# A 32-token local attention phase: scores one unit later, one more unit in flight, a new order of steps on every engine

### Which function is being tuned?

```python
def local_attention(q, k, v):          # window w = 32
    bq, bk, bv = blocks of 32 tokens
    bk2, bv2 = look(bk), look(bv)      # the block before and the own block: 64 keys
    sim = einsum('bhwie,bhwje->bhwij', bq, bk2) * QK_SCALE
    sim = where(mask, -max, sim)       # causal, and at most 32 tokens back
    attn = softmax(sim, -1)
    out = einsum('bhwij,bhwje->bhwie', attn, bv2)

def attn_layer(x, Wqkv, qs, ksc, Wo):
    q, k, v = split(x @ Wqkv, 3)       # 16 heads of 64
    q = l2norm(q) * qs
    k = l2norm(k) * ksc
    q = q * cos * scale + rotate_half(q) * sin * scale
    k = k * cos / scale + rotate_half(k) * sin / scale
    return local_attention(q, k, v) @ Wo
```

### Which lines change?

The scores of a unit are taken one iteration later than before, so the copies of q and k stand an iteration ahead of them; the steps behind the scores move with them, one more unit is in flight, and two waits are shifted to match. The step that copied q and k is split into two steps. On each of the four engines the order of the steps in an iteration is new; on VectorE the sum of squares now stands ahead of the rotary products.

```diff
--- before.py
+++ after.py
@@ -553,7 +553,7 @@
 
             done(pe, s.s_q_copied, n - 1)
             done(pe, s.s_k_copied, n - 1)
-            done(pe, s.s_output_added, n - 3)
+            done(pe, s.s_output_added, n - 4)
             for side, bank in ((0, p_qt), (1, p_kt)):
                 for c in range(4):
                     mm = nc.tensor.transpose(bank[:, c * P:(c + 1) * P], s.qkr[:, n % 2, side, c * P:(c + 1) * P], m.ident[:, :])
@@ -629,7 +629,7 @@
         def pe_project_out(pe, n):
             done(pe, s.s_output_copied, n)
 
-            done(pe, s.s_q_copied, min(n + 2, UNITS - 1))
+            done(pe, s.s_q_copied, min(n + 3, UNITS - 1))
             done(pe, s.s_output_added, n - 1)
             for c in range(4):
                 mm = nc.tensor.matmul(p_wo, att.wo[:, 4 * split(n)[1] + c, :], s.ot[:, c, :], start=c == 0, stop=True, skip_group_check=True)
@@ -668,12 +668,17 @@
             done(act, s.s_inverse, n - 1)
             nc.scalar.activation(s.y0[:, :], s.lnv[:, :], ACT.Exp, scale=-0.5, bias=8 * float(np.log(2.0))).then_inc(s.s_guess, 1)
 
-        def act_qk(act, n):
+        def act_q(act, n):
+            done(act, s.s_transposed, n)
+
+            done(act, s.s_scores, n - 1)
+            nc.scalar.activation(flat(s.qt[:, :, :]), p_qt, ACT.Copy).then_inc(s.s_q_copied, 1)
+
+        def act_k(act, n):
             tile, g = split(n)
             done(act, s.s_transposed, n)
 
             done(act, s.s_scores, n - 1)
-            nc.scalar.activation(flat(s.qt[:, :, :]), p_qt, ACT.Copy).then_inc(s.s_q_copied, 1)
             src = p_kt.rearrange("p (c i s t) -> p c i s t", c=4, i=2, s=2)
             for slot in range(2):
                 at = k_place(tile, g, slot)
@@ -830,48 +835,46 @@
 
             @block.tensor
             def _(pe):
-                for i in range(-1, UNITS + 3):
+                for i in range(-1, UNITS + 4):
+                    unit(pe_scores, pe, i - 2)
+                    unit(pe_transpose_weights, pe, i - 3)
                     unit(pe_qk, pe, i + 1)
-                    unit(pe_scores, pe, i - 1)
-                    unit(pe_project_out, pe, i - 3)
-                    unit(pe_transpose_weights, pe, i - 2)
+                    unit(pe_project_out, pe, i - 4)
+                    unit(pe_values, pe, i - 3)
                     unit(pe_v, pe, i)
-                    unit(pe_values, pe, i - 2)
                     unit(pe_transpose, pe, i)
 
             @block.scalar
             def _(act):
-                act_stage(act, 0)
-                act_stage(act, 2)
                 act.preload_act_table_set("natural_log_exp_and_others")
-                for i in range(-1, UNITS + 3):
-                    unit(act_weights, act, i - 3)
-                    unit(act_exp, act, i - 2)
-                    unit(act_out, act, i - 3)
-                    unit(act_qk, act, i - 1)
-                    unit(act_v, act, i - 1)
-                    if i > 0:
-                        unit(act_stage, act, i + 2)
-                    unit(act_guess, act, i)
-                    unit(act_squares, act, i + 1)
+                for i in range(-3, UNITS + 2):
+                    unit(act_v, act, i)
+                    unit(act_q, act, i)
+                    unit(act_stage, act, i + 3)
+                    unit(act_weights, act, i - 2)
+                    unit(act_k, act, i)
+                    unit(act_exp, act, i - 1)
+                    unit(act_squares, act, i + 2)
+                    unit(act_out, act, i - 2)
+                    unit(act_guess, act, i + 2)
 
             @block.vector
             def _(dve):
                 for i in range(-1, UNITS + 3):
+                    unit(dve_sums, dve, i + 1)
+                    unit(dve_rope, dve, i + 1)
                     unit(dve_maxima, dve, i - 1)
+                    unit(dve_weight_sums, dve, i - 1)
                     unit(dve_add, dve, i - 3)
-                    unit(dve_rope, dve, i + 1)
-                    unit(dve_sums, dve, i + 1)
-                    unit(dve_weight_sums, dve, i - 1)
 
             @block.gpsimd
             def _(pool):
                 for i in range(-1, UNITS + 2):
+                    unit(pool_rotate, pool, i)
+                    unit(pool_normalise, pool, i)
+                    unit(pool_clamp, pool, i + 1)
                     unit(pool_divide, pool, i - 2)
-                    unit(pool_newton, pool, i)
-                    unit(pool_normalise, pool, i)
-                    unit(pool_rotate, pool, i + 1)
-                    unit(pool_clamp, pool, i + 1)
+                    unit(pool_newton, pool, i + 1)
         m.phase_end()
```

### Where does the old version spend its time?

How to read it: one execution, slowest core, us unless ns; L and a number is a source line. 1 busy time by engine, 2 the same in 40 slices (tenths; PEclk the granted TensorE clock), 3 DMA queues, 4 the chain that set the end, 5 groups by cost and what they waited for, 6 DMA issues and landing times. The chain is left out here.

```text
span 5528.4 us, 198470 instructions
## 1 busy us (share of the span) xinstructions
PE 4928.1 (89%) x79698; PEld 3197.8 (58%) x79698; DVE 3654.9 (66%) x5907; ACT 3446.4 (62%) x7842; POOL 2985.0 (54%) x3701
## 2 busy tenths in 40 slices
PE   3888879998999889988999899988999868798898
PEld 1333356664666556664666566664666533575675
DVE  2777667764777467764777377755777344794893
ACT  3566757763777467764777377754777333673673
POOL 0000058872888268853888178854888000682880
PEclk7899999999999999999999899999999978999999
DMA  2100021110111011111111011110111000110111
GB/s 88 36 25 25 8 71 38 39 34 27 39 38 38 28 33 39 38 29 33 38 38 39 23 37 38 39 39 21 38 39 38 32 9 6 57 34 18 33 34 39
DMA packets 166644, 192.35 MB, mean 35 GB/s; under 512 B 49711, under 2 KB 119244, under 8 KB 164172
## 3 DMA queue, kind: packets, MB, share of 16 engines
q1 hardware_dynamic: 165708, 179.41, 12.1%
HBM read 44.87 MB, written 8.39 MB: 10 GB/s over the span
## 5 line engine op out<-in xcount | busy, mean ns | idle before, releaser
L790 POOL TENSOR_TENSOR arena<-arena 128x1024 f32<-128x1024 f32 x384 | 905.5, 2358 | 617.3 <-DVE arena L724 363.1
L708 ACT ACTIVATE arena<-psum 64x256 f32<-64x256 f32 x1536 | 580.3, 378 | 403.6 <-PE psum L626 390.3
L548 PE MATMUL psum<-arena 128*128 128x512 f32 x1536 | 747.9, 610 | 75.0 <-ACT arena L653 51.6
L796 POOL TENSOR_TENSOR arena<-arena,att_rinv 128x1024 f32<-128x1024 f32 x384 | 730.8, 1903 | 30.0
L439 POOL TENSOR_TENSOR arena<-arena,att_scale_qk 128x352 f32<-128x352 f32 x80 | 71.1, 928 | 1229.9 <-PEq L2125 595.6
L739 DVE TENSOR_REDUCE att_mx<-psum 128x8 f32<-128x512 f32 x384 | 265.4, 691 | 645.7 <-PE psum L589 645.7
L720 DVE TENSOR_TENSOR arena<-psum,arena 128x1024 f32<-128x1024 f32 x384 | 466.0, 1213 | 101.0 <-ACT arena L659 100.5
L626 PEld LDWEIGHTS psum<-arena 64*64 64x64 f32 x24576 | 399.5, 136 | 157.9 <-issue 157.7
L724 DVE TENSOR_TENSOR arena<-psum,arena 128x512 f32<-128x512 f32 x768 | 489.8, 678 | 0.0
L342 PE MATMUL psum<-hn,ffn_w 128*114 (+3 forms) x972 | 450.8, 615 | 32.0 <-ACT L360 32.0
L635 PE MATMUL psum<-arena 128*128 128x128 f32 x3072 | 459.9, 294 | 19.9 <-ACT arena L708 19.9
(11 more groups left out here) (207 smaller groups left out, 10443.2 us busy)
## 6 DMA issues: line engine op xcount, KB each, us to landing
arena<-arena SPq DMA_DIRECT2D x768, 64.0 KB
arena<-arena SPq DMA_DIRECT2D x1536, 32.0 KB
arena<-arena SPq DMA_DIRECT2D x128, 128.0 KB, 2.3
arena<-parts SPq DMA_DIRECT2D x384, 32.0 KB
arena<-in_L_wqkv SPq DMA_DIRECT2D x7, 1536.0 KB, 7.3
xres<-xa SPq DMA_DIRECT2D x32, 256.0 KB, 2.3
parts<-arena SPq DMA_DIRECT2D x16, 384.0 KB, 2.9
arena<-in_L_wo SPq DMA_DIRECT2D x7, 512.0 KB, 7.2
```

The costliest lines, as they stand in the source:

```text
L548: mm = nc.tensor.matmul(ps[:, side, :], s.h[:, tile % NT, :], att.wqkv[:, at:at + GW], start=True, stop=True, skip_group_check=True)
L708: ins = nc.scalar.activation(dst, src, ACT.Copy)
L790: nc.gpsimd.tensor_tensor(flat(s.qkr[:, n % 2, :, :]), flat(s.cos[:, :, :]), flat(s.sin[:, :, :]), ALU.add).then_inc(s.s_rotated, 1)
L796: nc.gpsimd.tensor_tensor(qk, qk, s.rinv[:, :].unsqueeze(2).to_broadcast([P, 2 * GH, HD]), ALU.mult).then_inc(s.s_normalised, 1)
```

### What were the times without the change?

| what | value |
|---|---|
| median of 3 runs (lowest, highest) | 5531.16 us (5525.19, 5540.85) |
| the profiled execution: its own time, its span | 5530.2 us, 5528.4 us |
| mean granted TensorE clock, share of full speed | 0.944 |
| TensorE matmuls busy | 4928.1 us, 89% of the span |
| TensorE weight loads busy (they overlap matmuls) | 3197.8 us, 58% |
| VectorE busy | 3654.9 us, 66% |
| ScalarE busy | 3446.4 us, 62% |
| GpSimd busy | 2985.0 us, 54% |

### What was expected?

The prediction took TensorE's matmuls to bound the kernel where the change acts: 5531 us, less 50 us of removed waits, plus 4 us for filling and draining, gives 5485 us, between 5440 and 5535 us 8 times in 10.

### Faster or slower?

The kernel now needs 1.3% less time.

The kernel after takes 5456.46 us (median of 5 runs, 5452.60 to 5463.28), the kernel before 5530.73 us in the same comparison. The ratio is 0.9872, with a 95% interval of 0.9855 to 0.9890: 74 us or 1.3% faster.

A forecast was written before the change was run, and what follows sets the result against it.

The forecast's parts named there:

- TensorE binds: Where the change acts, TensorE's matmuls set the pace, busy 49.02 of 50 us against 42.09 us for GpSimd.
- the scores' wait for the copy of k: TensorE's scores wait for ScalarE's copy of k, up to 0.2 us a unit; the change should remove this wait.
- The size of that wait, 42 to 56 us: Waits of 2.2 in 150 us over 2876 us give 42 us; upper bound 56 us; 50 us was taken.
- The bound of 56 us: Most the change could gain: all of TensorE's idle time in the stretch, 0.98 of 50 us.
- The loop of projection, squares, sums and rotary products: Bank pair of q and k: 6.56 us and some handovers, said to fit the wanted period of about 7.35 us.
- the rival for a slower kernel: ScalarE's squares and VectorE's sums delayed, period 7.6 us, about 5570 us; chance of slower by over 0.3%: 0.13.
- Filling and draining, 4 us more in all: One more unit in flight makes filling and draining longer in six layers, some 4 us in all.

### Why was the prediction nearly right?

The time, 5456 us, lies inside the range of 5440 to 5535 us and 29 us under the forecast of 5485 us.

**TensorE binds, and the scores' wait for the copy of k is what goes: right, and it is the main cause.** Before, the scores of a unit stood at the end of a chain on ScalarE, four copies of the weighted values, then q, then k, 2.93 us without a gap. The change takes the scores a unit later than these copies, and in the steady units the wait is gone from the trace. It is shown from the other side, too. With the kernel before left in its old order and with no lag, but one of the four copies left out, the mask, the first step of the scores, started 1.80 us behind the projection instead of 2.04 us, and the kernel took 5447 us instead of 5529 us. With the lag and a second buffer for the transposed q, in the old order, the mask came after 1.80 us as well, but the kernel still took 5519 us: there TensorE waited 73.7 us for GpSimd's normalisation instead of 25.1 us before, and the stretches between the layers' steady units grew. In the kernel after, with its new orders, that wait is 14.6 us. So the wait that goes is the cause, and the new orders, taken together, keep the next wait from taking the gain back.

**The size of that wait, 42 to 56 us: too small by about half.** The prediction added up idle time of TensorE, and an upper bound was taken from it. The recorded ends of matmuls hide part of a wait: where nothing held it up, the mask started 0.07 us before the recorded end of the projection, so a start at that end, with no idle time shown, is already late. From start to start the projection and the mask were 2.04 us apart before and are 1.80 us apart with the chain shortened: 0.24 us a unit, 92 us in 384 units. With the kernel after and staging moved behind the squares, where TensorE shows no idle time in the steady units, a unit takes 7.21 us instead of 7.52 us, and the whole is 127 us below before. The bound of 56 us was no bound.

**The loop of projection, squares, sums and rotary products fits into the shorter unit: wrong in every second unit.** It was said to be 6.56 us with little to spare, and its binding was the rival for a slower kernel, with ScalarE's copies and the exponential ahead of the squares as the reason. That is what happened, but only where staging, the copy of the next tile in every second unit, adds 0.62 us to ScalarE's queue. From the start of the projection to the end of the rotary products such a unit of the kernel after needs 7.2 to 7.5 us, the next projection starts 0.15 us behind them, and the unit takes about 0.3 us more. With staging moved behind the squares the loop took 6.56 us, just the sum that was given, with 0.63 us to spare, and the kernel took 5402 us instead of 5456 us: 55 us had been given back. A gain put too small by over 70 us and a loss of 55 us that was left out partly cancel. That the forecast came within 29 us is luck.

**Filling and draining, 4 us more in all: wrong sign, small.** By the traces a layer is 11.5 us shorter from squares to squares, of which 64 steady units are 10.0 us, so some 9 us went in six layers, not 4 us more. That holds the ends of the phases and the stages between them; they were not taken apart.

**What the prediction left out: the order of the steps is no ornament.** It took the lag to bring the gain by itself. With the lag alone and all queues in their old order the kernel took 6266 us, because the one buffer of transposed q then makes the next copy wait for the scores, 2.7 us a unit. With a second buffer it took 5519 us. With the scores moved first on TensorE instead it took 5777 us, and the trace shows them waiting for the output copies and the transposes waiting for GpSimd's normalisation. So the lag needs more of the new orders than this one move to pay. Which parts it needs is open: neither the rest of TensorE's new order nor those of ScalarE, VectorE and GpSimd, nor the copies of q and k in two steps, were run alone.

### What carries over to other kernels?

A step taken one unit later loses its wait for its own input, but whoever refills that input's buffer then waits for the step; look for the number of buffers and for the place of the step in its queue before counting on the lag. Measure a wait on TensorE from start to start of the two steps, against a unit where it doesn't wait, since idle time between records can show only part of it. Work done only in some iterations, such as staging a tile, belongs into an idle stretch of its queue, not ahead of a step on the tightest loop.

### What did the runs show of the hardware?

With its idle time recorded as 0.98 us in 50, TensorE still had 4% to give: the same arithmetic went from 7.52 us a unit in the kernel before to 7.21 us in the kernel after with staging moved, at a granted clock of 1.00 in the stretches shown of both. A busy share of 98% was no sign that only 2% were left. In the records the matmuls overlap: with nothing to wait for, the mask started 1.81 us behind the start of a projection that is recorded as 1.88 us long.
